# Query projection split by halves of its rows, routed bias loaded by itself, two maxima moved

**Profiler page.** How to read it: one execution, slowest core, us unless ns; L and a number is a source line. 1 busy time by engine, 2 the same in 40 slices (tenths; PEclk the granted TensorE clock), 3 DMA queues, 4 the chain that set the end, 5 groups by cost and what they waited for, 6 DMA issues and landing times.

```text
span 1629.6 us, 38402 instructions
## 1 busy us (share of the span) xinstructions
PE 1591.4 (98%) x10831; PEld 881.3 (54%) x10831; DVE 1338.4 (82%) x5428; ACT 1213.6 (74%) x3463; POOL 1140.6 (70%) x3057
## 2 busy tenths in 40 slices
PE   5999999999999999999999999999999999999999
PEld 2554445555555555555555555555555555544444
DVE  8998988898888988888888889888888888744444
ACT  6888877787888888888888888888888888522222
POOL 6889768777777877877777777778777778522221
PEclk9999999999999999999999999999999999999999
DMA  5887843333333333333333333333333332033333
GB/s 188 174 170 149 146 98 73 82 81 79 79 82 79 88 80 79 82 82 82 82 79 83 81 79 85 82 79 88 79 79 81 82 86 63 22 100 100 96 98 97
DMA packets 344866, 150.56 MB, mean 92 GB/s; under 512 B 308322, under 2 KB 309245, under 8 KB 344656
## 3 DMA queue, kind: packets, MB, share of 16 engines
q1 hardware_dynamic: 340908, 141.30, 38.8%
q10 hardware_dynamic: 3748, 6.82, 1.1%
HBM read 67.16 MB, written 6.55 MB: 45 GB/s over the span
## 4 chain that ended last, share of the span: by engine, by line
PE 82%; POOL 8%; issue 5%; DVE 3%; ACT 1%; DMA 1%; SPq 0%; POOLq 0%; DVEq 0%; ACTq 0%
PE bank L234 21%; PE bank L235 21%; PE bank L236 21%; PE bank L957 6%; PE bank L959 5%; PE bank L973 2%; POOL scratch L676 1%; PE bank L1006 1%; PE bank L1015 1%; PE bank L1007 1%; POOL acc_q L660 1%; DVE hb L248 1%; POOL scratch L665 1%; PE bank L989 1%; PE bank L991 1%
## 5 line engine op out<-in xcount | busy, mean ns | idle before, releaser
L234 PE MATMUL bank<-wh,scratch 128*128 128x512 f16 (+1 forms) x1656 | 628.1, 379 | 14.3 <-DMA scratch<-scratch 6.5
L235 PE MATMUL bank<-wl,scratch 128*128 128x512 f16 (+1 forms) x1656 | 627.6, 379 | 0.0
L236 PE MATMUL bank<-wh,scratch 128*128 128x512 f16 (+1 forms) x1656 | 627.6, 379 | 0.0
L1314 ACT ACTIVATE scratch<-bank,rc 128x128 f16<-128x128 f32 (+2 forms) x1456 | 395.1, 382 | 66.5 <-DVE rc L1655 44.3
L1665 DVE SCALAR_TENSOR_TENSOR scratch<-bank,rc,scratch 128x128 f16<-128x128 f32 (+2 forms) x1456 | 389.5, 341 | 41.1 <-ACT scratch L1314 41.1
L248 DVE BATCH_NORM_STATS2 hb<-bank 128x6 f32<-128x128 f32 (+1 forms) x1656 | 345.5, 278 | 10.4 <-PE bank L236 8.3
L236 PEld LDWEIGHTS bank<-wh,scratch 128*128 128x128 f16 (+1 forms) x1656 | 165.1, 100 | 192.5 <-issue 0.3
L234 PEld LDWEIGHTS bank<-wh,scratch 128*128 128x128 f16 (+1 forms) x1656 | 164.9, 100 | 174.6 <-DMA scratch<-scratch 17.3
L235 PEld LDWEIGHTS bank<-wl,scratch 128*128 128x128 f16 (+1 forms) x1656 | 165.2, 100 | 151.0 <-issue 0.5
L689 POOL TENSOR_TENSOR scratch<-xh,scratch 128x512 f16<-128x512 f32 (+1 forms) x182 | 210.2, 1155 | 22.6 <-ACT scratch L1290 22.6
L957 PE MATMUL bank<-scratch 128*128 128x132 f16 (+3 forms) x1616 | 204.5, 220 | 3.3 <-POOL scratch L711 2.1
(11 more groups left out here) (275 smaller groups left out, 2690.7 us busy)
## 6 DMA issues: line engine op xcount, KB each, us to landing
scratch<-in_ctx_dram SPq DMA_DIRECT2D x181, 256.0 KB, 2.9
scratch<-in_x_dram SPq DMA_DIRECT2D x50, 256.0 KB, 2.9
scratch<-scratch SPq DMA_TRANSPOSE x462, 2.4
out_dram<-scratch ACTq DMA_DIRECT2D x25, 256.0 KB, 2.3
qu<-in_L_xattn_w_in_dram SPq DMA_DIRECT2D x4, 512.0 KB, 7.6
qu<-in_L_xattn_w_out_dram SPq DMA_DIRECT2D x1, 2048.0 KB, 11.2
qu<-in_L_ffn_W_dram SPq DMA_DIRECT2D x1, 1024.0 KB
qu<-scratch SPq DMA_TRANSPOSE x50, 3.4
```

The costliest lines, as they stand in the source:

```text
L234: nc.tensor.matmul(bank[0:n, :], hi, w_hi, start=start, stop=False, skip_group_check=True)
L235: nc.tensor.matmul(bank[0:n, :], hi, w_lo, start=False, stop=False, skip_group_check=True)
L236: return nc.tensor.matmul(bank[0:n, :], lo, w_hi, start=False, stop=stop, skip_group_check=True)
L1314: last = nc.scalar.activation(kh[0:n, k, h, 2:RC], bank[0:n, n_h * D:n_h * D + D], ACT.Copy, scale=rc[0:n, k, h:h + 1])
```

**Old kernel.**

| what | value |
|---|---|
| median of 3 runs | 1632.96 us |
| the profiled execution: its own time | 1631.35 us |
| its span in the trace | 1629.6 us |
| TensorE (PE) busy | 1591.4 us, 98% |
| VectorE (DVE) busy | 1338.4 us, 82% |
| ScalarE (ACT) busy | 1213.6 us, 74% |
| GpSimd (POOL) busy | 1140.6 us, 70% |

**Computes.**

```python
def proj(t):                                   # t: rows of 512
    x = layer_norm(t, ln_g, ln_b) @ w_in.T     # 512 -> 1024 (8 heads of 128)
    ...
f_q, f_k, f_v = (proj(q), proj(k), proj(v))    # q: 32*100 rows; k = v: 32*722 rows
...                                            # cosine, covariance and variance mix
out = jnp.einsum('hqnm,hqmd->hqnd', mixed, f_v)
out = out @ w_out.T + b_out
x = x + out
...
idx = jnp.argmax(log_softmax(logits) + gumbel)
x = x + (layernorm(x) @ W[idx] + b[idx])       # the routed layer
```

**Change tried.** The change has these parts:

- The transposes of `xhh` and `xhl` count on semaphores of their own (`q_th` and `q_tl`).
- The projection of a query tile runs its eight matmuls with `xTh` after the wait for `xTh`, then waits for `xTl` and runs the four with `xTl`. The wait for the free bank comes first. The first tile waits for both.
- The writer of `xhh` (ScalarE) now waits for the transpose of `xhh` two tiles earlier alone, the writer of `xhl` (GpSimd) for that of `xhl`.
- The last row of the routed weights, which holds the bias, is left out of the load of the weights; the three loads are issued together, where the bias load before was issued two steps later behind a wait.
- The maxima over `woT[:, 0]` and `woT[:, 1]` move from key steps 0 and 1 to steps `SUMS_AT` and `SUMS_AT + 1`.

```diff
         def query_turned(i):
-            return 32 * (i // 2 + 1)
+            return 16 * (i // 2 + 1)
...
         q_th = [sem("q_th0"), sem("q_th1")]
+        q_tl = [sem("q_tl0"), sem("q_tl1")]
...
-                    sp.dma_start_transpose(out=xTl[:, k, :, :], in_=xhl[:, k, :]).then_inc(q_th[k], 16)
+                    sp.dma_start_transpose(out=xTl[:, k, :, :], in_=xhl[:, k, :]).then_inc(q_tl[k], 16)
...
-                    sp.dma_start(f_raw[:, :, :], f_rows).then_inc(ld_f, 16)
+                    sp.dma_start(f_raw[:, 0:CH - 1, :], f_rows[:, 0:CH - 1, :]).then_inc(ld_f, 16)
+                    sp.dma_start(f_raw[0:P - 1, CH - 1, :], f_rows[0:P - 1, CH - 1, :]).then_inc(ld_f, 16)
+                    sp.dma_start(f_raw[P - 1:P, CH - 1, :], ffn_b[bass.ds(idx, 1), :]).then_inc(ld_f, 16)
                     sp.dma_start(f_last, f_last_row.partition_broadcast(P)).then_inc(ld_last, 16)
-                    return idx
-
-                def load_routed_bias(idx):
-                    sp.wait_ge(ld_f, 16)
-                    sp.dma_start(f_raw[P - 1:P, CH - 1, :], ffn_b[bass.ds(idx, 1), :]).then_inc(ld_f, 16)
...
                     if i == 3:
-                        routed.append(load_routed())
-                    if i == 5:
-                        load_routed_bias(routed[0])
+                        load_routed()
...
                 def query_low(i, k):
                     pool.wait_ge(q_hi, i + 1)
-                    wait(pool, q_th[k], query_turned(i - 2))
+                    wait(pool, q_tl[k], query_turned(i - 2))
...
                     if at_seam(T):
-                        pool.wait_ge(q_th[k], query_turned(QT + T - 2))
+                        pool.wait_ge(q_tl[k], query_turned(QT + T - 2))
...
-                    pool.wait_ge(ld_f, 32)
+                    pool.wait_ge(ld_f, 48)
...
                 def query_proj(i, k, half):
+                    wait(pe, q_qcl, 2 * i + half - 3)
+                    bank, at = Q_PR[(2 * k + half) % 4], slice(half * HW, half * HW + HW)
                     pe.wait_ge(q_th[k], query_turned(i))
-                    wait(pe, q_qcl, 2 * i + half - 3)
-                    project(Q_PR[(2 * k + half) % 4], xTh[:, k], xTl[:, k], P, half).then_inc(q_proj, 1)
+                    for c in range(CH):
+                        nc.tensor.matmul(bank[:, :], xTh[:, k, c, :], wh[:, c, at], start=(c == 0), stop=False, skip_group_check=True)
+                        nc.tensor.matmul(bank[:, :], xTh[:, k, c, :], wl[:, c, at], start=False, stop=False, skip_group_check=True)
+                    pe.wait_ge(q_tl[k], query_turned(i))
+                    for c in range(CH):
+                        last = nc.tensor.matmul(bank[:, :], xTl[:, k, c, :], wh[:, c, at], start=False, stop=(c == CH - 1), skip_group_check=True)
+                    last.then_inc(q_proj, 1)
 
                 def first_query_proj(half):
                     pe.wait_ge(q_th[0], query_turned(0))
+                    pe.wait_ge(q_tl[0], query_turned(0))
...
                 def key_step(T):
...
-                    if T < 2:
-                        largest(woT[:, T:T + 1, :], o_tops[:, T:T + 1], 1).then_inc(o_bound, 1)
...
                     h = T - SUMS_AT
-                    if 2 <= h < H:
+                    if 0 <= h < H:
                         largest(woT[:, h:h + 1, :], o_tops[:, h:h + 1], 1).then_inc(o_bound, 1)
```

More of the change, by code:

```diff
@@ L558, in load_routed @@
                     f_last_row = ffn_W[bass.ds(idx, 1), DIM - 1, :].rearrange("a n -> (a n)")
-                    sp.dma_start(f_raw[:, :, :], f_rows).then_inc(ld_f, 16)
+                    sp.dma_start(f_raw[:, 0:CH - 1, :], f_rows[:, 0:CH - 1, :]).then_inc(ld_f, 16)
+                    sp.dma_start(f_raw[0:P - 1, CH - 1, :], f_rows[0:P - 1, CH - 1, :]).then_inc(ld_f, 16)
+                    sp.dma_start(f_raw[P - 1:P, CH - 1, :], ffn_b[bass.ds(idx, 1), :]).then_inc(ld_f, 16)
                     sp.dma_start(f_last, f_last_row.partition_broadcast(P)).then_inc(ld_last, 16)
-                    return idx
-                def load_routed_bias(idx):
-                    sp.wait_ge(ld_f, 16)
-                    sp.dma_start(f_raw[P - 1:P, CH - 1, :], ffn_b[bass.ds(idx, 1), :]).then_inc(ld_f, 16)
-                routed = []
                 def query_step(i, k):
```

**Estimate beforehand.** TensorE was taken to bound the touched stretch, only its query-stage idle time being winnable. Less 3 us for the halves, 0.5 us for the maxima, nothing for the bias load: 1632.96 - 3.5, about 1629.5 us, range 1625.5 to 1633.5 us.

**Effect.** Change in run time: +0.51%.

The changed kernel takes 1642.90 us (median of 5 runs, 1641.67 to 1644.69), the kernel before 1634.55 us (median of the 5 runs that now stand for it, 1631.65 to 1637.66). The ratio is 1.0051, with a 95% interval of 1.0034 to 1.0068: slower by 8.4 us. The profiled execution took 1642.90 us, with a span of 1641.1 us against 1629.6 us before; the profiled execution before took 1631.35 us, less than any of the five runs of its median.

What follows compares the result with a forecast made beforehand.

Steps and rivals of the forecast that it cites:

- the one on the load: Load of the routed bias: it waited for little, and moving it gives nothing.
- The step on what bounds the kernel: Query stage: TensorE bounds the stretch, so only its idle time can be gained, and that gain carries to the end.
- The term for the halves: Query projections: five transpose waits shortened by up to 1.3 us give about 4.5 us; 1.5 us returns as bank waits.
- the 3 us net: Query stage: 3 us less, what stays of about 4.5 us after 1.5 us returns as bank waits.
- The maxima: Key steps 0 and 1: removing two 0.67 us VectorE maxima gives 0.5 us; the 2.81 us context-load wait stays.
- The way to the other side: Query stage only trades transpose waits for bank waits, while the maxima (1.3 us) lengthen key steps: 1634.5 us.

**Why the prediction was wrong.**

The main cause of the measured 8.4 us is the load of the routed weights' last chunk as 127 rows. With this load put into the kernel before and nothing else changed, the time was 1642.7 us, 1.0052 of before (interval 1.0038 to 1.0067). With the load alone put back in the changed kernel it was 1634.3 us, 0.9997 of before. With 112 and 15 rows in place of 127 it was 1635.3 us, 1.0002 of before. The last of these has one load more than the changed kernel and the same bytes. So it is the number of rows, not the number of loads.

The step that failed is the one on the load. The prediction said of it that "the bias load waited for little, and moving it gives nothing", and put it at nothing; the load cost the 8.4 us. It looked only at the load that moved, and not at what became of the load of the weights: one transfer over 128 rows became one over 128 and one over 127. The trace after the change shows 26 GB/s at a share of 0.07, near one transfer engine of sixteen, at a time when every compute engine stood idle. 127 rows of 2 KB are 260,096 bytes, and at 26 GB/s they take 10.0 us. The Trainium skill, "DMA: Bandwidth & Descriptors", in the section on why a DMA increments its semaphore by 16, says that a transfer issued by the sync engine uses the largest number of engines up to 16 that divides the slowest dimension of both its sides, 16 for 128 rows and 1 for 127. The trace agrees with 0.07 and 26 GB/s, and 112 and 15 rows in place of the 127 took the loss away. The specifications of the same page of the Trainium skill give about 27 GiB/s, or 29 GB/s, for one engine; the trace shows 25 to 29 GB/s in windows of 0.5 us.

How the 10.0 us reach the query tiles: the sync engine issues the routed loads in the same queue as the transposes of the query tiles. Behind the 127 rows the issue of a 2 KB row took 5.23 us, and the next transpose's issue 4.94 us for 1.47 us before. The transposes that come first there are those of an earlier tile's normalised heads. ScalarE, which writes these heads' buffer again, stood idle for 10.58 us until they had landed, for 1.74 us before, and VectorE waited 9.87 us for ScalarE, for 1.02 us before. VectorE's step started at 62.98 us for 53.83 us, and the fourth query tile came late by the same 9.15 us; by the last tile it was 9.7 us. With the new load alone the same step was 9.02 us late and so was the tile.

TensorE's own loss stands beside this and is not its measure. The transpose of its query rows was issued at 59.59 us instead of 50.07 us, and it waited 9.42 us for it where it had waited 1.59 us. In that wait the granted clock fell to 0.50, and twelve matmuls took 4.46 us for 2.6 us. The Trainium skill, "TensorE: Matmul & The Clock Gate", in the part on the HAM clock gate, has the same two levels, and start distances of 215.7 and 426.7 ns for 512 columns; the rows here show 0.216 us before and 0.43 us in that stretch. With the new load alone TensorE lost 9.1 us by the wait and 1.5 us by the clock, 10.7 us, and the tiles came only 9.0 to 9.3 us late. So part of what TensorE lost was slack.

The loss is carried to the end: in the key stage TensorE worked without gaps (busy 100.0 of the 100 us from 300 us on, before the change), and the last key tile came 11.2 us late in this trace. Of these, 9.7 us are those of the query tiles; in the next 20 us the clock fell once more, after a wait of 2.4 us, to 0.50 and 0.72 in two windows of 2 us, which the trace before does not have. The medians differ by 8.4 us, less than the traces, as the profiled execution of the kernel before was faster than all its other runs.

The step on what bounds the kernel held in part. What is lost in the query stage is carried to the end. But the prediction took TensorE for what sets the pace of the query tiles, and counted each microsecond of TensorE's idle time saved there as won. The runs point to VectorE in that place: with the halves alone TensorE waited less for transposes and no tile came earlier. Before the change, between 60 and 190 us, VectorE waited 4.0 us for ScalarE and 3.3 us for GpSimd, and in no wait that the trace lists for TensorE.

The term for the halves, 4.5 us less 1.5 us that returns, was wrong in its second part. With the projection by halves alone the kernel took 1634.3 us, 0.9998 of before (interval 0.9989 to 1.0007). Waits for transposes fell by 4.0 us, from 6.1 to 2.1 us, near the 4.5 us of the forecast. But 3.0 us of them came back: waits for VectorE to free a bank rose from 4.2 to 6.0 us, and 1.2 us of waits for ScalarE appeared. Twice what was allowed for. The 1.0 us that was left was not won either: the query tiles came 0.3 to 0.8 us later than before, none earlier. From 30 to 205 us VectorE was busy for 161.1 of 175 us before the change, 92%, and TensorE for 164.4 us, 94%; the tiles came at VectorE's pace although TensorE was the busier of the two. The term that failed is thus the 3 us net, and what was measured is 0.5 us less by the medians, within the noise.

The maxima were given 0.5 us. The changed kernel with the load as before, which holds halves and maxima, took 1634.3 us, the same as the halves alone. So nothing of them shows; no run had them alone, and a gain or loss under 1 us cannot be told. The wait for the context load that stood behind the second maximum stayed, 3.12 us for 2.81 us, as was said.

The way to the other side that was named had two parts. The first, that the earlier start only trades waits for transposes against waits for banks, came true in the main. The second, the maxima costing 1.3 us in fuller key steps, is not where the loss lies: 9.15 us of lateness are there at 67 us of the span, before the first key tile.

**What to carry to other kernels.**

When a load is cut so that another can fill the rest, look at the number of rows that stay: 127 rows took about 10 us where 128 passed unnoticed, and 112 and 15 were as good as 128. Such a transfer is harmless by its size and harmful by what is issued behind it, so ask whose transposes share its queue. And the busiest engine need not be the one that sets the pace: before counting a shortened wait of TensorE (94% busy) as won, look whether the engine that reads its results, here VectorE at 92%, ever waited for it.

**What was not expected of the hardware.**

- The transfer engines moved 26 GB/s at a share of 0.07: a transfer over one engine is seen in the windows as a low rate in a stretch where something waits for DMA. The share alone can mislead, it read 0.75 two microseconds earlier at 30 GB/s.
- The slow transfer shows as long issue times behind it on the sync engine, 5.23 us for a row of 2 KB that takes 0.23 us when 112 and 15 rows stand ahead of it; its own issue took 0.31 us.
- After the idle stretch of 9.4 us the granted clock was 0.50 until about 66 us, which cost TensorE 1.9 us over twelve matmuls.
- After a wait of 2.2 to 2.4 us at the seam the clock fell in some traces and not in others. In the changed kernel it was 0.61 over the 4 us from 220 us, and in the three other traces with the projection by halves 0.83 over the 10 us from 210 us, about 1.7 us of clock. In the trace of the kernel before and in that with the new load alone it stayed at 1.00, after waits of 2.4 and 2.3 us. The repeated executions do not bear out a link with the halves: their mean granted clocks lie between 0.997 and 1.000 for the kernel before as for the halves alone. The profiled execution of the kernel before had 1.000. What decides whether the clock falls stays open.
